# Edge attributes of a graph network summed in 150 fixed runs of 1375 edges, between the pieces of the setup

## The chip, the core and the metric

The kernel runs on one core of one Trainium2 chip. The metric is device time in microseconds (us) of one execution. The kernel before takes 1407.87 us, the median of 3 runs (1405.51 to 1410.8).

A core has five engines, each with its own queue, which run side by side and wait for one another through semaphores: TensorE (PE; its weight loads are PEld), VectorE (DVE), ScalarE (ACT), GpSimd (POOL) and SyncE (SP, which only issues DMA transfers here). A `wait_ge` holds back everything behind it on its engine.

## The reference

6250 nodes with 128 features, 206250 directed edges sorted by their target `dst` (33 for each node in the mean), 64 attributes for each edge. Two graph convolutions with a residual, then a perceptron whose input holds the sum of the attributes over each node's incoming edges:

```python
h = relu(layernorm(x))
deg = segment_sum(ones, dst);  dis = rsqrt(max(deg, 1))      # self loops are added
norm = dis[src] * dis[dst]
for W, b in ((W1, b1), (W2, b2)):
    h = relu(segment_sum((h @ W)[src] * norm[:, None], dst) + b)
x = x + (relu(layernorm(x)) + h) * 0.5
h = relu(layernorm(x))
agg = segment_sum(edge_attr_64, dst)                         # 206250 x 64 -> 6250 x 64
h = concat([h, agg, u[batch]])                               # 128 + 64 + 64
x = x + leaky(leaky(h @ w1 + c1) @ w2 + c2) @ w3 + c3
```

The change concerns `agg`, and with it the setup that finds where each node's edges begin.

## The kernel before

The nodes stand in 49 blocks of 128 (6272 with padding). The program is a sequence of blocks, each of which hands every engine a queue of its own; no engine enters a block before all have left the one ahead.

*Setup* (L165 to L432). The first edge of each node is found by counting: 625 heads (every 330th target) are spread to all partitions by TensorE (`heads_p`), VectorE counts for each of 49 blocks how many heads lie below each node (L320), in seven batches of seven, POOL gathers by these counts the row of 330 targets in question (an indirect DMA for each block, L301), and VectorE counts again within it (L353). From the first edges come the degrees and their inverse roots (`dis`), over a turn on TensorE and round trips through HBM (`first_d`, `group_d`). Between these VectorE takes the node statistics (L330) and codes the edges (`ql`, L343 to L346), ScalarE normalises the nodes (L399), TensorE turns them (L427) and ScalarE stores them (`hT_d`). SyncE issues the loads (L243 to L251), the 6250 rows of `x` in two pieces (L157, L158).

*Attribute stage* (L436 to L620), a block of its own. For each of 98 groups of 64 nodes SyncE reads the group's first edge from `at_i` into a register and loads the 2432 edges from there: attributes `arows` (128 partitions x 19 edges x 64, 608 KB) and targets `adst`. VectorE makes the targets relative (L577, L580) and compares them with 0 to 63 (L584), which gives `ahot`, 128 x 19 x 64. TensorE multiplies, 19 times, the attributes of 128 edges (stationary, 64 columns) by their row of `ahot` (moving, 64 columns), in float32, and sums in PSUM (L543). VectorE adds the sum to `agg` (L568). Seven buffers turn. A count of rounds is read from memory, since a group with more than 2432 edges needs a second one. At the end SyncE stores `agg` to HBM (`agg_d`, L527) and waits for it. In the same block POOL scales the nodes and splits them with ScalarE into two halves of 16 bits, `g_hi` and `g_lo` (L495, L508, L498).

*Aggregations and layers.* Twice, adjacency tiles are made from one-hot products (`win_p`, copied to `adj_all`) and multiplied with `g_hi` and `g_lo`; then the second layer and the perceptron run over 13 pieces of columns, each of which loads its part of `agg_d` among others (L1143).

Of the kernel before, what the change touches and what calls it, by code (L numbers as in the profile page):

```python
# [17 lines left out]
ALU = mybir.AluOpType  # L18
ACT = mybir.ActivationFunctionType
# [6 lines left out]
P = 128  # L26
# [25 lines left out]
AC = 19  # L52
ASLOTS = AC * P
# [8 lines left out]
BIG = 8192.0  # L62
# [5 lines left out]
ROUNDS = -(-E // P) + 1  # L68


def build(nc, x, src, dst, attr, W1, b1, W2, b2, u, w1, c1, w2, c2, w3, c3, out):
    with ExitStack() as top:
# [14 lines left out]
        first_d = scratch("first_d", (NP + P,), F32)  # L87
        group_d = scratch("group_d", (NG + 2,), F32)
# [4 lines left out]
        agg_d = scratch("agg_d", (EF, NP), F32)  # L93
# [5 lines left out]
        gstart = sb("gstart", [P, NG + 2], F32)  # L99
# [5 lines left out]
        g_hi = sb("g_hi", [P, HI, F], F16)  # L105
        g_lo = sb("g_lo", [P, HI, F], F16)
# [3 lines left out]
        W1_sb = sb("W1_sb", [P, F], F32)  # L110
        b1_sb = sb("b1_sb", [P, 1], F32)
# [47 lines left out]

        operand_ctx = top.enter_context(ExitStack())  # L160
        h = sb("h", [P, HI, F], F32, operand_ctx)
        t = sb("h_t", [P, HI, F], F32, operand_ctx)


        with ExitStack() as ph:  # L165
            src_i = sb("src_i", [EPR, EPC], I32, ph)
            dst_i = sb("dst_i", [EPR, EPC], I32, ph)
            hi_i = sb("hi_i", [EPR, EPC], I32, ph)
            ql = sb("ql", [EPR, EPC, 2], F32, ph)
            qlpad = sb("qlpad", [P, PADC * 2], F32, ph)  # L170
            rel = sb("rel", [P, P], F32, ph)
            tgt = sb("tgt", [P, HI], F32, ph)
            heads_i = sb("heads_i", [1, NSR], I32, ph)
            heads = sb("heads", [1, NSR], F32, ph)
            heads_b = sb("heads_b", [P, NSR], I16, ph)
            rows = sb("rows", [P, HI, SR], I32, ph)
            cmp = sb("cmp", [P, 4, NSR], F16, ph)
            cnt = sb("cnt", [P, HI], F32, ph)
            cnt2 = sb("cnt2", [P, HI], F32, ph)
            row_i = sb("row_i", [P, HI], I32, ph)  # L180
            firstT = sb("firstT", [HI, P], F32, ph)
            nextT = sb("nextT", [HI, P], F32, ph)
            disT = sb("disT", [HI, P], F32, ph)
            rootT = sb("rootT", [HI, P], F32, ph)
            tmpT = sb("tmpT", [HI, P], F32, ph)
            groupT = sb("groupT", [HI, P // GN], F32, ph)
            pairT = sb("pairT", [HI, P // PN], F32, ph)
            mxT = sb("mxT", [HI, 1], F32, ph)
            endc = sb("endc", [1, P], F32, ph)
            cap = sb("cap", [1, 2, ROUNDS], F32, ph)  # L190
            len_g = sb("len_g", [1, NG], F32, ph)
            mx = sb("mx", [1, 2], F32, ph)
            rnd = sb("rnd", [1, 2], F32, ph)
            stats = sb("stats1", [P, HI, 6], F32, ph)
            mean_var = sb("mean_var1", [P, HI, 2], F32, ph)
            var, root, tmp, rstd, shift = (sb(f"{n}_x", [P, HI], F32, ph)
                                           for n in ("var", "root", "tmp", "rstd", "shift"))
            heads_p = ps("heads_p", [P, 1024], ph)
            firstT_p = ps("firstT_p", [HI, P], ph)
            dis_p = ps("dis_p", [P, HI], ph)  # L200
            mx_p = ps("mx_p", [1, HI], ph)
            tp = ps("tp1", [P, TB * P], ph)
            hT = sb("hT", [P, 2, TB * P], F32, ph)
            s_h = sem("s_h1", ph)
# [3 lines left out]

            s_edges = sem("s_edges", ph)
            s_iota = sem("s_iota", ph)  # L210
            s_codes = sem("s_codes", ph)
            s_pads = sem("s_pads", ph)
            s_stored = sem("s_stored", ph)
            s_heads = sem("s_heads", ph)
            s_heads_p = sem("s_heads_p", ph)
            s_rows_i = sem("s_rows_i", ph)
            s_rows = [sem(f"s_rows{b}", ph) for b in range(HI // SB)]
            s_first = sem("s_first", ph)
            s_firstT_p = sem("s_firstT_p", ph)
            s_firstT = sem("s_firstT", ph)  # L220
            s_first_d = sem("s_first_d", ph)
            s_next = sem("s_next", ph)
            s_root = sem("s_root", ph)
            s_var = sem("s_var", ph)
            s_mxT = sem("s_mxT", ph)
            s_mx_p = sem("s_mx_p", ph)
            s_disT = sem("s_disT", ph)
            s_dis_p = sem("s_dis_p", ph)
# [3 lines left out]
            s_lnvar = sem("s_lnvar", ph)  # L232
            s_lnroot = sem("s_lnroot", ph)
            s_shift = sem("s_shift", ph)
            s_w = sem("s_w1", ph)
            s_heads_f = sem("s_heads_f", ph)
# [3 lines left out]
            @block.sync  # L240
            def _(sp):
                with nc.allow_non_contiguous_dma(reason="one element of each row, once"):
                    sp.dma_start(heads_i[:, :], dst.rearrange("(a r c) -> a r c", a=1, c=SR)[:, :, 0]  # L243
                                 ).then_inc(s_heads, 16)
                sp.dma_start(dst_i[:, :], dst.rearrange("(p c) -> p c", p=EPR)).then_inc(s_edges, 16)
                sp.dma_start(src_i[:, :], src.rearrange("(p c) -> p c", p=EPR)).then_inc(s_edges, 16)
                sp.wait_ge(s_pad, 1)
                load_nodes(sp, h, s_x)
                sp.dma_start(W1_sb[:, :], W1).then_inc(s_w, 16)
                with nc.allow_non_contiguous_dma(reason="a bias, one element per partition"):  # L250
                    sp.dma_start(b1_sb[:, :], b1.rearrange("(p a) -> p a", a=1)).then_inc(s_w, 16)  # L251

                sp.wait_ge(s_pads, 2)
                sp.wait_ge(s_codes, 1)
                sp.dma_start(ql_d[0:E, :].rearrange("(p c) t -> p (c t)", p=EPR),
                             ql[:, :, :].rearrange("p c t -> p (c t)")).then_inc(s_stored, 16)
                sp.dma_start(ql_d[E:EP, :].rearrange("(p c) t -> p (c t)", p=P), qlpad[:, :]).then_inc(s_stored, 16)

                sp.wait_ge(s_firstT, 1)
                sp.dma_start(first_d[0:NP].rearrange("(p c) -> p c", p=HI), firstT[:, :]).then_inc(s_first_d, 16)  # L260
                sp.dma_start(first_d[NP:NP + P].rearrange("(a c) -> a c", a=1), endc[:, :]).then_inc(s_first_d, 16)
                sp.dma_start(group_d[0:NG].rearrange("(p c) -> p c", p=HI), groupT[:, :]).then_inc(s_first_d, 16)
                sp.dma_start(group_d[NG:NG + 2].rearrange("(a c) -> a c", a=1), endc[:, 0:2]).then_inc(s_first_d, 16)
                sp.wait_ge(s_first_d, 64)
                sp.dma_start(nextT[:, :], first_d[1:NP + 1].rearrange("(p c) -> p c", p=HI)).then_inc(s_next, 16)
                sp.dma_start(gstart[:, :], group_d.rearrange("(a c) -> a c", a=1).to_broadcast([P, NG + 2])
                             ).then_inc(s_next, 16)
                with nc.allow_non_contiguous_dma(reason="every other node's first edge, once"):
                    sp.dma_start(pstart[:, :], first_d[0:NP].rearrange("(b p t) -> p b t", p=TP, t=PN)[:, :, 0]
                                 ).then_inc(s_next, 16)  # L270
                sp.wait_ge(s_disT, 1)
                sp.dma_start(dis_d.rearrange("(p c) -> p c", p=HI), rootT[:, :]).then_inc(s_stored, 16)
                sp.wait_ge(s_next, 48)
                sp.wait_ge(s_w, 32)
                sp.wait_ge(s_stored, 48)

            @block.gpsimd
            def _(pool):
                nc.gpsimd.iota(rel[:, :], [[1, P]], base=0, channel_multiplier=-1,
                               allow_small_or_imprecise_dtypes=True).then_inc(s_iota, 1)  # L280
                nc.gpsimd.iota(tgt[:, :], [[P, HI]], base=0, channel_multiplier=1,
                               allow_small_or_imprecise_dtypes=True).then_inc(s_iota, 1)
                nc.gpsimd.iota(iota_mv[:, :], [[1, HI], [HI, PN]], base=0, channel_multiplier=0,
                               allow_small_or_imprecise_dtypes=True).then_inc(s_iota, 1)
                nc.gpsimd.iota(iota_lo[:, :], [[1, P]], base=0, channel_multiplier=0,
                               allow_small_or_imprecise_dtypes=True).then_inc(s_iota, 1)
                nc.gpsimd.memset(ones[:, :], 1.0).then_inc(s_iota, 1)
                nc.gpsimd.memset(qlpad[:, 0:PADC * 2:2], FAR).then_inc(s_pads, 1)
                nc.gpsimd.memset(qlpad[:, 1:PADC * 2:2], 0.0).then_inc(s_pads, 1)
                nc.gpsimd.iota(cap[:, 0, :], [[P, ROUNDS]], base=0, channel_multiplier=0,  # L290
                               allow_small_or_imprecise_dtypes=True).then_inc(s_iota, 1)
                nc.gpsimd.iota(cap[:, 1, :], [[ASLOTS, ROUNDS]], base=0, channel_multiplier=0,
                               allow_small_or_imprecise_dtypes=True).then_inc(s_iota, 1)
                nc.gpsimd.iota(pcode[:, :], [[MV * TP, FETCHES]], base=0, channel_multiplier=MV,
                               allow_small_or_imprecise_dtypes=True).then_inc(s_iota, 1)
                nc.gpsimd.memset(endc[:, :], float(E)).then_inc(s_iota, 1)

                for k in range(HI):
                    if k % SB == 0:
                        pool.wait_ge(s_rows_i, k // SB + 1)  # L300
# [1152 lines left out]
```

## Time and profile before

| | |
|---|---|
| time of the runs, median (lowest to highest) | 1407.87 us (1405.51 to 1410.8) |
| time of the profiled execution, and its span | 1405.73 us, 1404.0 us |
| PE, PEld, DVE, ACT, POOL busy, share of the span | 78%, 51%, 63%, 35%, 17% |
| TensorE's granted clock, mean | 0.953 |
| DMA | 270.87 MB, 193 GB/s in the mean |
| attribute stage, first to last matmul | 185.1 to 405.0 us |
| first operation of the next block | 416.44 us |

The span runs from the first to the last instruction of the profiled execution; the few microseconds around it belong to the time of the execution. Busy shares are means over stages with different limits. Matmuls overlap in the pipeline, so that the mean duration of one record (223 ns at L543) is more than what one adds to the time; a float32 matmul of this kernel leaves two records.

### The profile page before, as it was taken

Reading aid. Unit: us, or ns where it says so; the run is one execution under the profiler, and the core shown is the slowest. Engines: PE = TensorE matmul, PEld = TensorE weight load, DVE = VectorE, ACT = ScalarE, POOL = GpSimd, SP = SyncE. Lnnn points to the kernel's source line nnn. Section 1 sums busy time; section 2 is a strip of 40 time slices with the busy share of each in tenths; the row PEclk is TensorE's granted clock in tenths of the full one; section 3 lists DMA queues with packets and bytes.
Section 4 is the critical chain, followed back from the end, with each engine's and each line's share of the span. In section 5 each row is a group of like instructions: output and inputs, shape, how many; then the busy total and the mean of one; then the engine's idle time right before and its main releaser. Section 6 shows DMA issues by size and latency. Waiting matters only on the chain. (4 is left out here: it accounts for less than half of the span.)

```text
span 1404.0 us, 31517 instructions
## 1 busy us (share of the span) xinstructions
PE 1100.2 (78%) x10132; PEld 721.0 (51%) x10132; DVE 889.1 (63%) x1543; ACT 492.3 (35%) x1080; POOL 236.0 (17%) x170
## 2 busy tenths in 40 slices
PE   0012079999954879999999999646999999999974
PEld 0001079999953556666666666322444444444432
DVE  7465698888846979999999996350233233222231
ACT  0025100000004868888888887140111212211211
POOL 5710520000004652223323000220000000000000
PEclk9999999999985989999999999887999999999996
DMA  7413178889840455456665446887777777777700
GB/s 194 150 63 112 54 225 295 279 287 283 288 105 23 162 174 167 167 168 217 215 216 185 160 160 204 275 303 234 223 225 232 233 238 241 246 250 247 194 14 11
DMA packets 232032, 270.87 MB, mean 193 GB/s; under 512 B 31146, under 2 KB 202707, under 8 KB 231804
## 3 DMA queue, kind: packets, MB, share of 16 engines
q1 hardware_dynamic: 137400, 173.78, 40.0%
q10 hardware_dynamic: 89904, 81.89, 17.6%
q0 software_dynamic: 4688, 14.70, 3.3%
q8 instruction: 23, 0.38, 0.1%
q14 instruction: 17, 0.13, 0.0%
HBM read 178.73 MB, written 91.61 MB: 193 GB/s over the span
## 5 line engine op out<-in xcount | busy, mean ns | idle before, releaser
L779 ACT CAST adj_all<-win_p 128x392 f32 x784 | 346.7, 497 | 43.8 <-PE win_p L829 22.1
L829 PEld LDWEIGHTS win_p<-mv,st 128*128 128x128 f16 x3136 | 212.6, 100 | 141.1 <-ACT adj_all L779 25.3
L829 PE MATMUL win_p<-mv,st 128*128 128x98 f16 x3136 | 255.0, 211 | 18.1 <-ACT adj_all L779 15.2
L727 DVE TENSOR_TENSOR st<-iota_lo,code 128x2048 f16 x196 | 243.8, 1244 | 28.9 <-PE win_p L829 15.7
L543 PE MATMUL agg_p<-ahot,arows 128*64 128x64 f32 x3724 | 219.8, 223 | 34.5 <-DVE ahot L584 34.5
L1381 PE MATMUL dense_p_b<-adj_all,g_hi 128*128 128x512 f16 (+1 forms) x637 | 231.6, 371 | 19.1 <-SPq L1131 16.3
L844 PE MATMUL dense_p<-adj_all,g_hi 128*128 128x448 f16 x686 | 241.1, 351 | 1.3 <-DVE total L738 0.8
L844 PE MATMUL dense_p<-adj_all,g_lo 128*128 128x448 f16 x686 | 241.7, 352 | 0.0
L543 PEld LDWEIGHTS agg_p<-ahot,arows 128*64 128x64 f32 x3724 | 219.7, 139 | 34.5 <-DVE ahot L584 34.5
L1381 PE MATMUL dense_p_b<-adj_all,g_lo 128*128 128x512 f16 (+1 forms) x637 | 231.3, 370 | 0.0
L727 DVE TENSOR_TENSOR mv<-iota_mv,code 128x1568 f16 x196 | 191.5, 977 | 0.0
L584 DVE TENSOR_TENSOR ahot<-iota_n,arel 128x1216 f32<-128x1216 f32 x98 | 139.7, 1425 | 3.3
L1235 DVE SCALAR_TENSOR_TENSOR a<-z 128x1024 f32<-128x1024 f32 (+1 forms) x26 | 30.3, 1164 | 144.8 <-ACT z L1286 144.8
L768 ACT CAST code<-code_p 128x896 f32 (+1 forms) x14 | 12.7, 906 | 298.8 <-PE code_p L817 279.8
L1381 PEld LDWEIGHTS dense_p_b<-adj_all,g_hi 128*128 128x128 f16 x637 | 62.8, 99 | 98.7 <-issue 19.6
L427 PE MATMUL tp<-ident,h 128*128 128x128 f32 x49 | 13.5, 429 | 114.0 <-ACT h L399 88.5
L1381 PEld LDWEIGHTS dense_p_b<-adj_all,g_lo 128*128 128x128 f16 x637 | 62.9, 99 | 73.7 <-issue 14.1
L1286 ACT ACTIVATE z<-zz_p,c_sb 128x512 f32<-128x512 f32 (+1 forms) x52 | 31.6, 659 | 161.9 <-PE zz_p L1345 94.2
L677 POOL CAST start_i<-start 112x2 int32 (+1 forms) x14 | 50.9, 3636 | 193.1 <-PE code_p L817 192.7
L1169 POOL DMA_DIRECT2D out_dram<-xt x12 | 9.2, 766 | 435.9 <-DVE xt L1242 435.9
L844 PEld LDWEIGHTS dense_p<-adj_all,g_hi 128*128 128x128 f16 x686 | 67.3, 98 | 6.9 <-issue 1.9
L427 PEld LDWEIGHTS tp<-ident,h 128*128 128x128 f32 x49 | 8.8, 216 | 118.8 <-ACT h L399 104.6
(163 smaller groups left out, 984.8 us busy)
## 6 DMA issues: line engine op xcount, KB each, us to landing
adj_d<-adj_all ACTq DMA_DIRECT2D x14, 5488.0 KB, 19.4
adj_all<-adj_d SPq DMA_DIRECT2D x11, 6272.0 KB, 23.6
arows<-in_edge_attr_dram SPq DMA_DIRECT2D x98, 608.0 KB, 3.5
adj_all<-adj_d SPq DMA_DIRECT2D x7, 896.0 KB, 9.9
disb<-dis_d SPq DMA_DIRECT2D x24, 256.0 KB, 4.7
hT_d<-hT ACTq DMA_DIRECT2D x12, 256.0 KB, 2.8
cur<-hT_d SPq DMA_DIRECT2D x12, 256.0 KB, 6.8
h1T_d<-total SPq DMA_DIRECT2D x12, 256.0 KB, 6.7
```

The lines of the kernel that those rows point to most:

```text
L427: ins = nc.tensor.transpose(tp[:, c * P:(c + 1) * P], h[:, k + c, :], ident[:, :])
L543: ins = nc.tensor.matmul(agg_p[k][:, :], rows[:, k, c, :], hot[:, k, c, :], start=(c == 0), stop=(c == AC - 1))
L584: nc.vector.tensor_tensor(hot[:, k, :, :], iota_n[:, :].unsqueeze(1).to_broadcast([P, AC, GN]), arel[:, k, 1, :].unsqueeze(2).to_broadcast ...
L677: nc.gpsimd.tensor_copy(start_i[:, h, :], start[:, bass.ds(i * 4 + 2 * h, 2)]).then_inc(indices, 1)
L727: ins = nc.vector.tensor_tensor(hot[:, bass.ds((b * BG + j) % 2, 1), u, :, :] .rearrange("p a w (n t) -> p (a w) n t", t=2), iota[:, :].re ...
L768: nc.scalar.copy(code[:, bass.ds(b % 2, 1), :, :, :].rearrange("p a t w d -> p (a t w) d"), code_p[:, :, :, :].rearrange("p t k w -> p (t ...
L779: nc.scalar.copy(adj[:, bass.ds(b % 2, 1), :, bass.ds(j * GN + k * WN, WN)] .rearrange("p b h d -> p (b h) d"), win_p[:, k % 4, 0:WP * MV] ...
L829: ins = nc.tensor.matmul(win_p[:, k % 4, 0:WP * MV] .rearrange("p (h c t) -> p h c t", c=WP, t=PN)[:, :, c, :], st[:, odd, k // UW, pair, ...
L844: ins = nc.tensor.matmul(dense_p[:, half, 0:BN], g[:, c, :], adj[:, half, c, :], start=(c == 0 and g is g_hi), stop=(c == HI - 1 and g is ...
L1235: nc.vector.scalar_tensor_tensor(out=a[:, :, 0:w], in0=z[:, :, 0:w], scalar=SLOPE, in1=z[:, :, 0:w], op0=ALU.mult, op1=ALU.max).then_inc(a ...
L1286: ins = nc.scalar.activation(z[:, q, 0:w], zz_p[:, q, 0:w], ACT.Identity, bias=bias[:, q:q + 1])
L1381: ins = nc.tensor.matmul(dense_p[:, h, 0:n * P], g[:, k, :], adj_in[:, h, k, 0:n * P], start=(k == 0 and g is g_hi), stop=(k == HI - 1 and ...
```

## The change

The groups of 64 nodes give way to 150 runs of 1375 consecutive edges (125 partitions x 11). Where a run lies in the edges is fixed; which nodes it covers is not. Each run's targets are made relative to the run's first target once, at the program's start (`arel`, turned by TensorE and copied by ScalarE to `relT`). Three runs are a unit: one load of 1.056 MB, one comparison of 125 x 33 x 48, 33 matmuls with a moving operand of 48 columns into 144 columns of PSUM, and three additions to `agg` at columns that VectorE reads into a register from `base_i`. Five units are a turn, ten turns the whole. A run that spans 48 nodes or more makes another round necessary.

The block of the attribute stage is gone. The units stand between the pieces of the setup: turns 0 to 2 with the counts, 3 and 4 with the node statistics, 5 to 7 with the codes and the recounts, 8 with the degrees, roots and starts; turn 9 stands in the loop over rounds. `agg` stays in SBUF, and the store and the thirteen loads of `agg_d` go. ScalarE issues the loads of `x`, of the edges and the stores; it scales the nodes in ten pieces, and POOL subtracts in ten. The gathered rows have three buffers of seven instead of 49. Degrees come from a matmul that shifts the first edges by one, instead of a round trip. `mv` of the aggregations lies in a part of `adj_all` that is unused there.

The diff, cut to its core:

```diff
-AC = 19
-ASLOTS = AC * P
+AP = 125
+AC = 11
+AE = AP * AC
+AT = E // AE
+AW = 48
+AQ = 3
+AU = 5
+TURNS = AT // (AQ * AU)
+TA, TB_, TC = 3, 5, 8
+SLOT = (0, 1, 2, 0, 1)
...
             @block.sync
+                def load_unit(r, i, k):
+                    n = (r * TURNS + i) * AU + k
+                    gate(sp, s_summed, n + 1)
+                    sp.dma_start(arows[:, k, :, :, :].rearrange("p q c f -> p q (c f)"),
+                                 attr[bass.ds((i * AU + k) * (AQ * AE), AQ * AE), :]
+                                 .rearrange("(q p c) f -> p q (c f)", q=AQ, p=AP)).then_inc(s_loaded[k], 16)
...
             @block.vector
+                def make_hot(r, i, k):
+                    n = (r * TURNS + i) * AU + k
+                    dve.wait_ge(s_summed, n + 4)
+                    nc.vector.tensor_tensor(
+                        hot[:, SLOT[k], :, :], iota_w[:, :].unsqueeze(1).to_broadcast([AP, AQ * AC, AW]),
+                        relT[:, bass.ds((i * AU + k) * AQ, AQ), :].rearrange("p q c -> p (q c)")
+                        .unsqueeze(2).to_broadcast([AP, AQ * AC, AW]), ALU.is_equal).then_inc(s_hot, 1)
+                def add_unit(r, i, k):
+                    n = (r * TURNS + i) * AU + k
+                    at = [dve.value_load(base_i[0:1, bass.ds((i * AU + k) * AQ + q, 1)], min_val=0, max_val=NP)
+                          for q in range(AQ)]
+                    dve.wait_ge(s_summed, n + (AU + 1))
+                    for q in range(AQ):
+                        dve.wait_ge(s_moved, n * AQ + (q + 2 * AQ))
+                        nc.vector.tensor_tensor(agg[:, bass.ds(at[q], AW)], agg[:, bass.ds(at[q], AW)],
+                                                agg_p[0:EF, SLOT[k], q * AW:(q + 1) * AW], ALU.add).then_inc(s_moved, 1)
+                with dve.Fori(0, TA) as i:
+                    unit(i, 0)
+                    count_rows(i * 2 + 1)
+                    unit(i, 1)
+                    unit(i, 2)
+                    count_rows(i * 2 + 2)
+                    unit(i, 3)
+                    unit(i, 4)
...
             @block.scalar
+                act.wait_ge(s_pad, 1)
+                load_nodes(act, h, s_x)
+                act.dma_start(W1_sb[:, :], W1).then_inc(s_w, 16)
...
+                for f, (t, c, n) in enumerate(AFILL):
+                    act.wait_ge(s_aturned, f + 1)
+                    nc.scalar.copy(relT[:, t:AT:2, c:c + n].rearrange("p q c -> p c q"),
+                                   agg_p[0:AP, f % 2, 0:n * AH].rearrange("p (c q) -> p c q", q=AH)
+                                   ).then_inc(s_akept, 1)
...
             @block.tensor
+                def sum_unit(r, i, k):
+                    n = (r * TURNS + i) * AU + k
+                    gate(pe, s_loaded[k], (r * TURNS + i + 1) * 16)
+                    gate(pe, s_hot, n + 1)
+                    gate(pe, s_moved, n * AQ + AQ)
+                    for q in range(AQ):
+                        for c in range(AC):
+                            ins = nc.tensor.matmul(agg_p[0:EF, SLOT[k], q * AW:(q + 1) * AW], arows[:, k, q, c, :],
+                                                   hot[:, SLOT[k], q * AC + c, :], start=(c == 0), stop=(c == AC - 1))
+                    ins.then_inc(s_summed, 1)
...
-                            sp.dma_start(agg[:, h, 0:w], agg_d[:, cols]).then_inc(small_ready[h], 16)
```

SyncE's queue at the program's start, in the kernel before (`heads_i` the heads, `h` the nodes, `W_sb` and `b_sb` the first layer's weights and bias):

```order
L243 DMA heads_i<-in_dst_dram 1x625x1
L245 DMA dst_i<-in_dst_dram 125x1650
L246 DMA src_i<-in_src_dram 125x1650
L157 DMA h<-in_x_dram 128x48x128 [waits s_pad1]
L158 DMA h<-in_x_dram 106x128
L249 DMA W_sb<-in_L_gnn_W_dram 128x128
L251 DMA b_sb<-in_L_gnn_b_dram 128x1
```

ScalarE's queue at the program's start, in the changed kernel (`agg_p` holds the turned relative targets there):

```order
L167 DMA h<-in_x_dram 128x48x128 [waits s_pad1]
L168 DMA h<-in_x_dram 106x128
L560 DMA W_sb<-in_L_gnn_W_dram 128x128
L562 DMA b_sb<-in_L_gnn_b_dram 128x1
L565 ACT_TABLE_LOAD
L565 COPY relT<-agg_p 125x6x75 [waits s_aturned]
L565 COPY relT<-agg_p 125x5x75 [waits s_aturned]
L565 COPY relT<-agg_p 125x6x75 [waits s_aturned]
L565 COPY relT<-agg_p 125x5x75 [waits s_aturned]
L570 DMA dst_i<-in_dst_dram 125x1650 [waits s_heads_p,s_arel]
```

The loads of the nodes have moved from SyncE's queue to the head of ScalarE's, ahead of the four copies that the first comparison waits for; the edges come behind them.

VectorE in the loop of the attribute stage, kernel before (one group; `arel` the relative targets):

```order
L577 ISA
L577 TENSOR_SCALAR arel<-pos,over 128x19
L579 ISA
L580 REGISTER_ALU
L580 SCALAR_TENSOR_TENSOR arel<-adst,gbase,arel 128x19
L583 REGISTER_ALU
L584 TENSOR_TENSOR ahot<-iota_n,arel 128x1216
L567 ISA
L568 ISA
L568 TENSOR_TENSOR agg<-agg,agg_p 64x64
```

VectorE in the straight code of turns 5 to 7 of the changed kernel, one unit and the recount behind it:

```order
L384 TENSOR_TENSOR ahot<-iota_w,relT 125x1584 [waits s_summed]
L392 TENSOR_LOAD base_i
L392 ISA x2
...
L397 ISA [waits s_moved,s_summed]
L397 TENSOR_TENSOR agg<-agg,agg_p 64x48
...
L423 TENSOR_SCALAR cmp,cnt2<-rows,tgt 128x330 [waits s_recounted,s_rows2]
L423 TENSOR_SCALAR cmp,cnt2<-rows,tgt 128x330 x6
```

The two operations that made the targets relative are gone; three register loads stand behind the comparison of the next unit, ahead of the wait for TensorE's sum of this one, and the setup's recount stands behind the additions.

## Rows read from the trace of the kernel before

**Rows 1.** windows of 35 us: busy us (instructions) of each engine, TensorE clock, DMA share, GB/s
```profile
0.00:35.00 35.00, 2.47 (x4) 1.16 (x4) 27.21 (x74) 1.28 (x1) 19.97 (x31) 1.00 0.79 193
...
140.00:175.00 35.00, 0.94 (x4) 0.68 (x3) 22.12 (x24) 5.90 (x3) 20.14 (x7) 1.00 0.17 51
...
245.00:280.00 35.00, 35.00 (x604) 35.00 (x603) 31.31 (x65) 0.00 (x0) 0.00 (x0) 1.00 0.88 284
```

**Rows 2.** lines, 0 to 440 us: operation, shapes, count | busy us, mean ns | idle before
```profile
L543 PE MATMUL agg_p<-ahot,arows 128*64 128x64 f32 x3724 | 219.8, 223 | 34.5 <-DVE ahot L584 34.5
...
L584 DVE TENSOR_TENSOR ahot<-iota_n,arel 128x1216 f32<-128x1216 f32 x98 | 139.7, 1425 | 3.3
...
L320 DVE TENSOR_SCALAR_CACHE_REDUCE cmp<-heads_b,tgt 128x625 f16<-128x625 int16 x49 | 39.1, 861 | 2.6 <-DVE cmp L320 2.6
...
L353 DVE TENSOR_SCALAR_CACHE_REDUCE cmp<-rows,tgt 128x330 f16<-128x330 int32 x49 | 23.5, 551 | 0.0
...
L568 DVE TENSOR_TENSOR agg<-agg,agg_p 64x64 f32 (+1 forms) x98 | 20.4, 208 | 6.2 <-PE agg_p L543 5.9 <-issue 0.3
...
L399 ACT ACTIVATE h<-h,shift_x,rstd_x 128x128 f32<-128x128 f32 x49 | 20.2, 482 | 6.4 <-ACT hT L393 4.7 <-DVE shift_x L339 1.7
...
L427 PE MATMUL tp<-ident,h 128*128 128x128 f32 x49 | 13.5, 429 | 114.0 <-ACT h L399 88.5 <-ACT hT L393 25.5
```

**Rows 3.** timeline at the attribute stage's end: start us, us, engine, line, operation
```profile
405.34 0.21 DVE L606 TENSOR_SCALAR want<-want 128x98 f32<-128x98 f32 x1 [0.16 <-DVE agg L568]
...
405.58 0.59 SPq L527 DMA_DIRECT2D agg_d<-agg  x1
...
407.49 0.16 DVE L620 RECIPROCAL scale<-inv 128x1 f32<-128x1 f32 x1
...
416.44 0.21 POOL L698 COPY start<-pstart 112x28 f32<-112x28 f32 x1 [9.25 <-SPq L634]
```

**Rows 4.** chain that ended last, last layer: start us, us, eight 512-column float32 records
```profile
1008.74 3.43 PE zz_p L1353 x8
```

**Rows 5.** timeline, VectorE between the setup and the attribute stage
```profile
155.40 10.65 DVE L561 CAST at_i<-at_f 1x98 int32<-1x98 f32 x1
...
165.98 0.19 DVE L590 TENSOR_SCALAR over<-want 128x98 f32<-128x98 f32 x1
```

**Rows 6.** timeline, SyncE's queue at the first two groups of the attribute stage
```profile
167.28 0.39 SPq L520 DMA_DIRECT2D arows<-in_edge_attr_dram  x1
...
167.87 0.35 SPq L523 DMA_DIRECT2D adst<-in_dst_dram  x1
...
169.19 0.33 SPq L520 DMA_DIRECT2D arows<-in_edge_attr_dram  x1
```

**Rows 7.** timeline, SyncE's queue at the program's start: x's tail, W1
```profile
4.80 29.99 SPq L158 DMA_DIRECT2D h<-in_x_dram  x1
...
34.83 1.89 SPq L249 DMA_DIRECT2D W_sb<-in_L_gnn_W_dram  x1
```

**Rows 8.** windows: the attribute stage's first 3 us; two stretches of the first aggregation
```profile
185.00:188.00 3.00, 2.89 (x27) 2.90 (x28) 2.86 (x7) 0.00 (x0) 0.00 (x0) 1.00 0.02 5
...
458.00:460.00 2.00, 0.90 (x16) 0.75 (x16) 2.00 (x3) 1.70 (x5) 0.00 (x0) 1.00 0.00 0
...
460.00:462.00 2.00, 1.49 (x16) 1.27 (x16) 2.00 (x3) 1.41 (x4) 0.00 (x0) 0.51 0.00 0
```

**Rows 9.** timeline, VectorE in the setup, 64 to 90 us
```profile
64.44 0.17 DVE L325 TENSOR_SCALAR cnt<-cnt 128x7 f32<-128x7 f32 x1 [9.04 <-remote]
...
68.61 0.29 DVE L330 BATCH_NORM_STATS2 stats<-h 128x6 f32<-128x128 f32 x1 [1.11 <-issue]
...
84.01 5.51 DVE L330 BATCH_NORM_STATS2 stats<-h 128x6 f32<-128x128 f32 x28 [0.40 <-issue]
```

**Rows 10.** timeline, the switch from the setup's block to the attribute block
```profile
147.65 0.21 DVE L380 COPY dis<-dis_p 128x49 f32<-128x49 f32 x1 [0.43 <-PE dis_p L432]
...
149.14 0.17 POOL L485 IOTA pos<- 128x19 f32 x1 [72.21 <-POOLq L165]
```

More of the change, by code:

```diff
@@ L61 @@
 NSR = E // SR
-BIG = 8192.0
 FAR = 1e6
@@ L241, in _ @@
             def _(sp):
-                with nc.allow_non_contiguous_dma(reason="one element of each row, once"):
+                with nc.allow_non_contiguous_dma(reason="one element of each row or tile, once"):
                     sp.dma_start(heads_i[:, :], dst.rearrange("(a r c) -> a r c", a=1, c=SR)[:, :, 0]
                                  ).then_inc(s_heads, 16)
-                sp.dma_start(dst_i[:, :], dst.rearrange("(p c) -> p c", p=EPR)).then_inc(s_edges, 16)
-                sp.dma_start(src_i[:, :], src.rearrange("(p c) -> p c", p=EPR)).then_inc(s_edges, 16)
@@ L247, in _ @@
[L247 to L256, printed above, removed]
@@ L263, in _ @@
[L263 to L270, printed above, removed]
@@ L328, in _ @@
-                dve.wait_ge(s_x, 32)
-                for k in range(HI):
-                    ch.step(nc.vector.bn_stats(stats[:, k, :], h[:, k, :]))
-                ch.wait()
-                for k in range(HI):
-                    ch.step(nc.vector.bn_aggr(mean_var[:, k, :], stats[:, k, :]))
-                ch.wait()
-                nc.vector.tensor_scalar(var[:, :], mean_var[:, :, 1], EPS, None, ALU.add).then_inc(s_lnvar, 1)
-                dve.wait_ge(s_lnroot, 1)
-                inverse_root(ch, rstd[:, :], root[:, :], var[:, :], tmp[:, :])
@@ new lines, in _ @@
+                dve.wait_ge(s_x, 32)
+                for m in range((TB_ - TA) * AU):
+                    unit(TA + m // AU, m % AU)
+                    if m < HI // SB:
+                        for k in range(m * SB, (m + 1) * SB):
+                            ch.step(nc.vector.bn_stats(stats[:, k, :], h[:, k, :]))
+                    if m == HI // SB:
+                        ch.wait()
+                        for k in range(HI):
+                            ch.step(nc.vector.bn_aggr(mean_var[:, k, :], stats[:, k, :]))
+                        ch.wait()
+                        nc.vector.tensor_scalar(var[:, :], mean_var[:, :, 1], EPS, None, ALU.add).then_inc(s_var, 1)
+                    if m == HI // SB + 1:
+                        dve.wait_ge(s_root, 1)
+                        inverse_root(ch, rstd[:, :], root[:, :], var[:, :], tmp[:, :])
+                        nc.vector.scalar_tensor_tensor(out=shift[:, :], in0=mean_var[:, :, 0], scalar=-1.0,
+                                                       in1=rstd[:, :], op0=ALU.mult, op1=ALU.mult).then_inc(s_shift, 1)
@@ new lines, in _ @@
+                with dve.Fori(0, rounds) as r:
+                    start = first_turn(dve, r)
+                    with dve.Fori(start, TURNS) as i:
+                        make_hot(r, i, 0)
+                        for k in range(AU):
+                            if k + 1 < AU:
+                                make_hot(r, i, k + 1)
+                            add_unit(r, i, k)
+                    nc.vector.tensor_scalar(iota_w[:, :], iota_w[:, :], float(AW), None, ALU.add).then_inc(s_turn, 1)
+                    nc.vector.tensor_scalar(base_i[:, :], base_i[:, :], AW, NP, ALU.add, ALU.min).then_inc(s_turn, 1)
+                    gate(dve, s_turn, r * 2 + 2)
@@ new lines, in _ @@
+                act.dma_start(W1_sb[:, :], W1).then_inc(s_w, 16)
+                with nc.allow_non_contiguous_dma(reason="a bias, one element per partition"):
+                    act.dma_start(b1_sb[:, :], b1.rearrange("(p a) -> p a", a=1)).then_inc(s_w, 16)
+                for f, (t, c, n) in enumerate(AFILL):
[3 more added lines that the diff above has]
+                                   ).then_inc(s_akept, 1)
@@ L622, in build @@
+                            sum_unit(r, i, k)
         operand_ctx.close()
```

620 lines of the change are left out of this document (329 added, 291 removed).

## The prediction

> **What bounds the kernel now.** I read the page first, its forty slices: the two aggregations and the last layer keep TensorE at nine tenths and are untouched; what the change touches is the first 416 us. The windows of that part come next [rows 1]. Up to 175 us the setup runs with TensorE almost idle, DMA at 193 GB/s at first and at 51 at the end; then the attribute stage holds TensorE at 35.00 of 35 us, VectorE at 31.31 and DMA at 284 GB/s. So two stages follow each other, the first without TensorE or DMA work to speak of and bound by VectorE and round trips, the second bound by TensorE: 3724 records in 219.8 us are 59.0 ns each, end to end, and 38 of them a group of 64 nodes [rows 2]. The stage's last rows show what hangs on its end: VectorE finishes at 407.5 us, but the next block starts only at 416.44, because SyncE stores the sums (issued at 405.58) and waits for the landing [rows 3]. That 416.44 is the mark that I move; what follows it takes 1404.0 - 416.4 = 987.6 us and is taken as unchanged.
>
> **The change part by part.** The work of a unit (three runs of 1375 edges), from rows of before:
> - TensorE: 33 matmuls, 66 records. The moving operand shrinks from 64 to 48 columns, the stationary stays 64 columns. Two bounds. If columns streamed set the pace: a 512-column record takes 3.43 / 8 = 0.429 us [rows 4], 0.84 ns a column, so 64 columns are 53.6 ns of the 59.0, and 48 would give 45.6 ns, 3.01 us a unit. If the weight load sets it, 59.0 ns stay, 3.89 us. Below and above these I see no reason to go at full clock. I take 3.89: the nearest row is this very record with this very weight [rows 2].
> - The row shows 59.0 ns where both operands have 64 columns, so it can't tell the two apart. The Trainium skill (TensorE: Matmul & The Clock Gate, LDWEIGHTS (loading the stationary operand)) has the load's time follow the stationary columns alone, P / 1.2 ns, 53 ns for 64; its section Back-to-back issue gap says that load and matmul set the spacing together. By the load rule 48 columns save nothing; by its isolated gap, N / 2.4 + 2.5 ns, they would. No run of before shows which.
> - VectorE: one comparison of 1584 instead of 1216 elements, 1.425 x 1584 / 1216 = 1.86 us, and three additions of 0.21 us, chained, so some 0.24 each, 0.72 [rows 2]: 2.58 us. The two small operations per group go. New are three register loads per unit. They are issued behind the next comparison: the register load behind the conversion that POOL held until 166.05 us cost nothing, the next operation started at 165.98 [rows 5], so a load runs beside a busy VectorE. Their cost is between nothing and 3 x 0.7 us (what the loop step with such a load takes over one without: 1.32 against 0.59 us between SyncE's issues [rows 6]); under the 1.86 us comparison I take nothing.
> - DMA: 3 x 1375 x 256 bytes = 1.056 MB; at the 284 GB/s of the old stage [rows 1] 3.72 us. So TensorE 3.89, DMA 3.72 and VectorE 2.58 us: all 50 units alone would be 194 us.
>
> Then where VectorE's setup pieces stand between units:
> - *Start, to 35 us.* The relative numbers are copied by ScalarE, and the order puts ScalarE's copies behind its load of x. That load's second piece blocked SyncE's queue from 4.80 to 34.8 us in before, with the weights' 1.89 us behind it [rows 7]. Now x (3.2 MB) goes first on its queue, but beside 0.8 MB of destinations and five units (5.3 MB) on SyncE's. Alone, at 193 GB/s, 17 us; last of all 9.3 MB, 48 us. I take ScalarE free at 30, weights and bias by 32.4, four copies and two sets of transposes: first comparison at 35 us; both ends give 22 and 50.
> - *Turns 0 to 2* (15 units, six of seven counting batches). A batch is 7 x 39.1 / 49 = 5.6 us plus two small links, 6.1 us [rows 2]. VectorE: 5 x 2.58 + 12.2 = 25.1 us a turn. Two of the five units run under a batch, three at TensorE's 3.89 instead of 2.58 us: 29 us. TensorE stands idle in each batch for about 6.1 + 0.72 + 1.86 - 3.89 = 4.8 us. Rows show it working at the lower clock after an idle stretch: 27 records in the first 2.89 us, 107 ns each against 59.0 in the mean (though the clock column says 1.00 there); and later, for the same 16 records, 0.90 us at a grant of 1.00 and 1.49 us at 0.51 [rows 8]. I add 4 us a turn: 33 x 3 = 99, to 134 us.
> - *Turns 3 and 4* (10 units, node statistics): 49 statistics at 5.51 / 28 = 0.20 us [rows 9], 1.4 beside each of seven units: 2.58 + 1.4 = 4.0 each, then 5 us of aggregates and root: 45, to 179 us.
> - *Turns 5 to 7* (15 units, codes 4.9 us, 49 recounts at 23.5 / 49 = 0.48 us [rows 2], 28 of 49 gathers, 13 batches of transposes). VectorE 2.58 + (4.9 + 23.5) / 15 = 4.5 us a unit; TensorE 3.89 and, four in each of 13 units, transposes of 13.5 / 49 = 0.28 us (half at full clock, so 0.8 in between) [rows 2], 4.7; DMA 15 x 3.72 = 56 us, and gathers 4.7, codes 1.7 and nodes 3.2 MB, 34 us at the same rate, 90, less five units already fetched, 71, 4.8 a unit. Three engines within 7%; with their jitter I take 5.1: 76, to 255 us.
> - *Turn 8*, with the degrees, roots and starts between its units: 5 x 3.89 + 3: 22, to 277. *Turn 9*: the wait for the starts, a fresh comparison, 5 x 3.89: 25, to 302 us. The scale's chain, 2 us (405.34 to 407.65 before) [rows 3]: 304.
> - ScalarE beside it: the operand's ten pieces, 49 scalings like the 49 of L399, 20.2 us [rows 2], and ten copies, an estimated 10: some 30 us from about 263, to 293. That hides behind turn 9; were turn 9 faster, this would be next. POOL's ten differences run there too. In before a small conversion took VectorE 10.65 us, beside POOL's scaling of all 49 blocks [rows 5]; so up to 11 us, 1.1 a piece, can fall on VectorE, which has 1.3 us free per unit there: 0 to 5, taken as 0.
> - In the Trainium skill (SBUF — State Buffer, SBUF: two separate sides) such a pair shares one port that is held for a whole instruction, which speaks against ten differences beside comparisons; the row agrees with its 10.65 us.
> - *End.* No store is waited for: the block switches 1.3 us after the last engine (147.86 to 149.14 us between the old blocks) [rows 10]. Next block at 305.5 instead of 416.4: 111 us less. In the last layer thirteen loads of the sums go, 0.5 us of SyncE issue each, mostly beside TensorE: 1 us, between 0 and 6.
>
> Sum: 1405.7 (the profiled execution; its span is 1404.0) - 111 - 1 = 1293.7, and the median of the runs is 2.1 above that execution: 1295.
>
> **The rivals.**
> - *Columns set TensorE's pace* (3.01 us a unit) and no clock is lost: turns 0 to 2 lose 3 x (3 x 0.88 + 4) = 20 us, turns 8 and 9 another 9: 1266; with ScalarE free at 17 us, 1253. For it: the column arithmetic reproduces 59.0 ns within 5.4. Against: DMA's 3.72 us a unit remains.
> - *The half clock holds for half of the units*: 25 x 3.89 = 97 us more where TensorE is alone, less where VectorE covers: some 60, 1355. For it: the clock's fall at 460 us, between groups of matmuls [rows 8]. Against: in the old stage continuous work brought it up, and the mean of its 3724 records is 59.0 ns. Over the whole stage it would be 50 x 7.8 + 35 + 3, next block at 428 us: 1420.
> - *VectorE starves on its issue, slower than before.* While the gathers ran, from 64 us on, VectorE's operations came 1.40 us apart (1.11 idle, 0.29 busy) and one waited 9.04 us, with no engine or transfer named as the cause; the same statistics ran at 0.20 us from 84.01 on [rows 9]. If that belongs to the gathers, it now falls into turns 5 to 7, on an engine with 60 + 102 operations there: 162 x 1.40 = 227 us instead of 76, 1295 + 151 = 1446. It decides from a spacing of 1.15 us (the 111 us that are won). Against: until 44 us the counts ran beside gathers at 0.80 us each.
> - *The window of 48 nodes is too narrow*, and the stage repeats: 50 x 3.89 = 195 us more, 1490. In the inputs as drawn the widest run spans 44 nodes (at 33 edges a node a run has 41.7), so one round does.
>
> **How the numbers follow.** Forecast, between 1270 and 1325 (ScalarE free early or late, DMA slower in turns 5 to 7): 0.69. Columns set the pace: 0.15, 1250 to 1270. Half clock for half of the units: 0.07; for all: 0.02. Starved issue: 0.06, of which half is a partial one below 1400. Second round: 0.01. Range 1250 to 1345: the first two cases and the lighter part of the third. A change under 0.5% (7 us) can't be told from none here: faster 0.93, within 0.5% 0.02, slower 0.05.
>
> **What would show it.** The first comparison of a unit near 35 us, behind the copies that end when ScalarE's load of x is issued; 66 records in 3.9 us (not 3.0) in turns 8 and 9; TensorE's granted clock at 1.00 from turn 3 on and below it in turns 0 to 2; VectorE without nameless gaps in turns 5 to 7; POOL's first row of the next block near 305 us and no SyncE store before it. The forecast is wrong if that last mark lies beyond 360 us or before 260, or if the rest of the span isn't 987 us.

## The result and the profile after: slower, 1521.95 us

The changed kernel takes 1521.95 us (median of 10 runs, 1512.49 to 1534.51) against 1408.1 us of the kernel before (10 runs beside it): 1.081 times the time, with a 95% interval of 1.0771 to 1.0846. The forecast was 1295 us and faster. The profiled execution took 1517.93 us, with a span of 1516.2 us.

I compared the two traces stage by stage. The slices of the page come first: TensorE's busy tenths and the share of the 16 DMA engines, 40 equal slices of 37.9 us.

```profile
PE   3378887975887738799999999965699999999984
...
DMA  6333333354433104446654665479767888767810
```

From the second slice to the twelfth DMA stands at three to five tenths, where the old stage had 0.88 [rows 1]. In this part TensorE's busy share swings between 0.3 and 0.9. The next view is of two stretches (columns as in [rows 1]): one in turns 0 to 2, and the last turn.

```profile
140.00:175.00 35.00, 31.12 (x287) 30.60 (x286) 18.34 (x42) 0.00 (x0) 0.00 (x0) 1.00 0.32 129
485.00:520.00 35.00, 35.00 (x330) 34.99 (x329) 10.02 (x16) 4.84 (x12) 5.90 (x4) 1.00 0.19 73
```

Two things can be read here. DMA runs at a share of 0.32, as much as 5.1 of 16 engines, and at 129 GB/s. And in the last turn TensorE works without a gap, yet issues 330 records in 35.00 us, 106 ns each, where the old stage issued 604 in the same time. The DMA view of 140 to 175 us (the share in 40 slices of it, in tenths, then the queue's packets, MB and share) shows that nothing else to speak of was under way, and that the loads never paused:

```profile
DMA  3333333333333333333333333333333333333333
...
q1 hardware_dynamic: 1621, 4.51, 32.3%
```

4.51 MB in 35 us are 4.3 units' loads: a unit's 1.056 MB at 129 GB/s take 8.2 us, against the 3.72 us of the forecast. The groups of the page (busy, mean of one, idle time ahead and what ended it) show TensorE's part:

```profile
L643 PE MATMUL agg_p<-ahot,arows 125*64 125x48 f32 x3300 | 361.5, 307 | 112.7 <-DMA arows<-in_edge_attr_dram 79.5
L397 DVE TENSOR_TENSOR agg<-agg,agg_p 64x48 f32 x150 | 29.6, 197 | 286.0 <-PE agg_p L643 256.5
```

3300 records in 361.5 busy us are 109.5 ns each, not 59.0 [rows 2], and TensorE waited another 79.5 us for loads. VectorE, the bound of the old setup, now waits 256.5 us for TensorE. The last rows of the stage (start, us, engine, line) give the mark of the forecast:

```profile
484.75 35.41 PE L643 MATMUL agg_p<-ahot,arows 125*64 125x48 f32 x330 [6.50 <-DVE ahot L384]
```

```profile
520.40 0.85 DVE L397 TENSOR_TENSOR agg<-agg,agg_p 64x48 f32 x3 [6.18 <-PE agg_p L643]
...
523.25 0.16 DVE L554 RECIPROCAL scale<-inv 128x1 f32<-128x1 f32 x1
528.17 0.21 POOL L794 COPY start<-pstart 112x28 f32<-112x28 f32 x1 [5.21 <-SPq L729]
```

The next block's first row on POOL is at 528.17 us, before at 416.44 [rows 3]: 111.7 us later, and the execution is 1517.93 - 1405.73 = 112.2 us longer. All of the loss lies ahead of this mark. What follows it takes 1516.2 - 528.2 = 988.0 us, as forecast (987).

So there were two suspects, and the trace of the change alone can't say what each is worth, since the loads hide a slow TensorE and a slow TensorE hides the loads.

### The profile page after: what moved, and what is told of

Its sections match the earlier page's. It is cut to its first block and busy times, and to the rows that moved or that the text cites. A ratio compares the mean times of both kernels' runs of the same rounds, so it can differ in the third digit from the quotient of the medians.

```text
span 1516.2 us, 29933 instructions
## 1 busy us (share of the span) xinstructions
PE 1251.9 (83%) x9738; PEld 865.4 (57%) x9739; DVE 787.9 (52%) x1352; ACT 516.1 (34%) x1144; POOL 239.3 (16%) x177
## 5 line engine op out<-in xcount | busy, mean ns | idle before, releaser
L643 PE MATMUL agg_p<-ahot,arows 125*64 125x48 f32 x3300 | 361.5, 307 | 112.7 <-DMA arows<-in_edge_attr_dram 79.5
L643 PEld LDWEIGHTS agg_p<-ahot,arows 125*64 125x64 f32 x3300 | 355.5, 226 | 122.0 <-issue 121.8
L925 PEld LDWEIGHTS win_p<-adj_all,st 128*128 128x128 f16 x3136 | 214.7, 101 | 141.8 <-ACT adj_all L875 25.8
L925 PE MATMUL win_p<-adj_all,st 128*128 128x98 f16 x3136 | 257.4, 212 | 18.2 <-ACT adj_all L875 16.0
L823 DVE TENSOR_TENSOR adj_all<-iota_mv,code 128x1568 f16 x196 | 191.7, 978 | 0.0
L397 DVE TENSOR_TENSOR agg<-agg,agg_p 64x48 f32 x150 | 29.6, 197 | 286.0 <-PE agg_p L643 256.5
L362 POOL DMA_INDIRECT rows<-in_dst_dram,row_i x49 | 57.4, 1171 | 328.2 <-DVE cmp L423 256.0
L384 DVE TENSOR_TENSOR ahot<-iota_w,relT 125x1584 f32<-125x1584 f32 x50 | 91.5, 1832 | 3.4 <-issue 2.9
```

What stands on the lines that cost most here:

```text
L362: nc.gpsimd.indirect_dma_start(out=rows[:, k % (RB * SB), :], out_offset=None, in_=dst.rearrange("(r c) -> r c", c=SR), in_offset=bass.Ind ...
L384: nc.vector.tensor_tensor(hot[:, SLOT[k], :, :], iota_w[:, :].unsqueeze(1).to_broadcast([AP, AQ * AC, AW]), relT[:, bass.ds((i * AU + k) * ...
L643: ins = nc.tensor.matmul(agg_p[0:EF, SLOT[k], q * AW:(q + 1) * AW], arows[:, k, q, c, :], hot[:, SLOT[k], q * AC + c, :], start=(c == 0), ...
L823: ins = nc.vector.tensor_tensor(hot[:, bass.ds((b * BG + j) % 2, 1), u, :, :] .rearrange("p a w (n t) -> p (a w) n t", t=2), iota[:, :].re ...
L925: ins = nc.tensor.matmul(win_p[:, k % 4, 0:WP * MV] .rearrange("p (h c t) -> p h c t", c=WP, t=PN)[:, :, c, :], st[:, odd, k // UW, pair, ...
```

## The experiments

Theory A: a load of 125 partitions runs on 5 of 16 DMA engines, and TensorE stays at its lower clock in these matmuls; each alone takes the gain. The diffs are cut to their core, with `...` for what is left out. The rivals: the loads alone, the clock alone, and a clock that has nothing to do with the matmul's shape. Ratios are to runs of the kernel before beside them (1410 us), with 95% intervals.

**Two transfers for a unit**

```diff
-sp.dma_start(arows[:, k, ...], unit).then_inc(s_loaded[k], 16)
+for a, b in ((0, 112), (112, AP)):
+    sp.dma_start(arows[a:b, k, ...], unit[a:b]).then_inc(s_loaded[k], 16)
```

> The changed kernel with each unit's load issued as two transfers, partitions 0 to 111 and 112 to 124; nothing else. Theory A (two causes, each alone enough to take the gain: the load of 125 partitions runs on 5 of 16 DMA engines, and TensorE stays at its lower clock with a 48-column moving operand): the loads no longer bound, DMA share in 140 to 175 us well above 0.32, but a unit still takes 66 records of 107 ns, 7.1 us; 50 of them, 35 us of start and 15 us of setup between them put the next block near 425 us instead of 525, and the kernel at 1405 to 1430 us. Rival B (the loads alone): 3.9 us a unit, TensorE at 59 ns as soon as it works without waiting, 1290 to 1340 us. Rival C (the clock alone, or the shape of the load doesn't matter): within 10 us of the changed kernel, 1510 to 1530 us, DMA share 0.32 as before.

Measured: 1438.02 us, ratio 1.0212 (1.0172 to 1.0253), the next block at 443.9 us. 84 us come back, but the kernel is still slower than before. Its windows:

```profile
35.00:70.00 35.00, 24.46 (x226) 24.04 (x224) 21.06 (x48) 0.00 (x0) 15.12 (x13) 1.00 0.96 225
175.00:210.00 35.00, 35.00 (x331) 35.00 (x330) 18.10 (x56) 0.00 (x0) 0.00 (x0) 1.00 0.59 149
...
405.00:435.00 30.00, 30.00 (x284) 30.00 (x284) 7.74 (x15) 1.22 (x4) 1.80 (x2) 0.50 0.01 1
```

DMA now reaches a share of 0.96, and later idles for TensorE, which issues 331 records in 35 us. In the last row the clock column has a recorded value: 0.50, the 1.2 GHz level, with 284 records in 30 us, 106 ns. That is the pace of 43 of the 50 units, also where the column says 1.00; the column first leaves 1.00 at 273 us, so ahead of that the pace is the evidence and not the column. But seven units, between 246 and 312 us, were faster in whole or in part, four of them throughout. The first of these stands behind four transposes (start, us, engine, line):

```profile
245.04 1.10 PE L660 MATMUL tp<-ident,h 128*128 128x128 f32 x4
246.07 4.05 PE L645 MATMUL agg_p<-ahot,arows 125*64 125x48 f32 x66
```

66 records of the same 125 rows by 48 columns in 4.05 us are 61 ns each. The shape can thus run at the fast pace, and one execution has it at both: 61 ns ahead of the recorded fall of the clock, and 106 where 0.50 is recorded. That is what speaks for the clock, and against an operand that is slow in itself. Rival B (loads alone) falls; theory A stands in the main, 8 us above its range.

**64 moving columns, loads as they were**

```diff
-agg_p[0:EF, SLOT[k], q * AW:(q + 1) * AW], arows[:, k, q, c, :], hot[:, SLOT[k], q * AC + c, :]
+agg_p[0:EF, SLOT[k], q * 64:(q + 1) * 64], arows[:, k, q, c, :], hot_all[:, at:at + 64]   # 16 columns on
```

> The changed kernel with 64 moving columns in each matmul instead of 48: the operand reads the next row's first 16 columns, and those 16 columns of the product are dropped; the loads are as they were. Theory A: the loads still bound at 129 GB/s, 8.2 us a unit, so 1485 to 1520 us, with DMA share 0.32; but where TensorE works without a gap (the last turn, where 330 records took 35.4 us) its records come down from 107 to about 59 ns, and that turn to some 20 us. Rival C (the clock alone): 1290 to 1340 us. Rival D (the clock has nothing to do with the columns, and TensorE is at its lower level because it waited before): records of 107 ns throughout, the last turn too, within 7 us of the changed kernel.

Measured: 1523.34 us, ratio 1.0827 (1.077 to 1.0883): within 7 us of the changed kernel, as rival D had it, and 3 us above theory A's range. But the records did change:

```profile
L647 PE MATMUL agg_p<-ahot,arows 125*64 125x64 f32 x3300 | 277.8, 266 | 207.5 <-DMA arows<-in_edge_attr_dram 186.1
```

TensorE is busy for 277.8 us instead of 361.5, and waits for loads 186.1 us instead of 79.5: what it gains, it waits. Rival C (the clock alone) falls, and so does rival D, whose records stay at 107 ns. The last turn did not come to 20 us as I had expected, because the loads were still arriving in it.

**Both edits**

> Both edits: two transfers a unit and 64 moving columns. Theory A: what the prediction had, 3.9 us a unit where TensorE is alone, DMA near 284 GB/s, next block at 300 to 340 us, 1290 to 1330 us. Rival B (loads alone): the same as with two transfers and 48 columns. Rival D (TensorE's clock has another cause): 107 ns a record, 1405 to 1430 us. If neither cause is what I think: over 1480 us.

Measured: 1358.58 us, ratio 0.9634 (0.9591 to 0.9678): 163 us less than the changed kernel, and faster than before. The two edits give 84 us and nothing alone, and 163 us together. Here are two of its windows, its last turn, and its matmuls:

```profile
140.00:175.00 35.00, 28.06 (x429) 27.73 (x428) 26.41 (x70) 0.00 (x0) 0.00 (x0) 0.90 0.74 192
...
355.00:360.00 5.00, 5.00 (x89) 5.00 (x88) 2.77 (x6) 0.00 (x0) 0.00 (x0) 1.00 0.02 3
```

```profile
340.01 22.10 PE L649 MATMUL agg_p<-ahot,arows 125*64 125x64 f32 x330 [5.79 <-DVE ahot L388]
```

```profile
L649 PE MATMUL agg_p<-ahot,arows 125*64 125x64 f32 x3300 | 234.9, 240 | 83.2 <-DVE ahot L388 39.1
```

From 140 to 175 us, where the changed kernel moved 129 GB/s, it is 192, with times in between in which the loads wait for TensorE. The 330 records of the last turn take 22.10 us instead of 35.41; in it 89 records in 5 us are at full clock (a stretch counts the records cut by its edges, so they are nearer 59 than 56 ns); over the stage the mean is 71 ns. With 1358.6 it stays 64 us above the forecast: theory A names the two large causes, but its 1290 to 1330 us was missed too.

**The kernel before with 48 moving columns**

```diff
-nc.tensor.matmul(agg_p[k][:, :], rows[:, k, c, :], hot[:, k, c, :],
+nc.tensor.matmul(agg_p[k][:, 0:48], rows[:, k, c, :], hot[:, k, c, 0:48],
```

> The kernel before with 48 of the 64 moving columns in the attribute stage, and additions of 48 (the sums of the last 16 nodes of each group are left out). Theory A (TensorE stays at its lower clock with 48 moving columns): 38 records of 107 ns are 4.07 us a group, 98 of them 399 us instead of 220, so 1575 to 1600 us. Rival (columns set the pace): 45.6 ns a record, the stage bound by VectorE at 2.0 us a group or DMA, 1385 to 1408 us. Rival D (the weights set the pace at full clock): 59 ns, 1400 to 1415 us.

Measured: 1408.17 us, ratio 0.9991 (0.9975 to 1.0006). So my theory of the columns was incomplete: 48 columns came up to full clock there.

```profile
188.00:189.00 1.00, 1.00 (x12) 1.00 (x12) 0.93 (x3) 0.00 (x0) 0.00 (x0) 1.00 0.00 0
189.00:190.00 1.00, 1.00 (x20) 1.00 (x19) 1.00 (x3) 0.00 (x0) 0.00 (x0) 1.00 0.56 68
```

A stretch counts every record that it cuts, and the records overlap, so 12 in 1 us are some 107 ns apart and 20 are 59: the pace changes at 189 us, and from then on it is that of 64 columns. At full clock 48 columns take as long as 64. What else was different in the changed kernel? Its matmuls have 125 rows, these 128.

**The kernel before with 125 rows and 48 columns**

```diff
-nc.tensor.matmul(agg_p[k][:, :], rows[:, k, c, :], hot[:, k, c, :],
+nc.tensor.matmul(agg_p[k][:, 0:48], rows[0:125, k, c, :], hot[0:125, k, c, 0:48],
```

> The kernel before with 125 of 128 rows and 48 of 64 moving columns in the attribute stage's matmuls, additions of 48; the loads stay at 128 partitions (left out: the edges in three partitions of each group, and 16 nodes of each group). With 48 columns and 128 rows its records came down from 107 to 59 ns after the first 4.8 us of the stage; in the changed kernel records of 125 rows and 48 columns stayed at 107 ns through 35 us without a gap. Theory R (the 125 rows, together with the 48 columns, keep TensorE at its lower clock): 107 ns throughout, 4.07 us a group, 1575 to 1600 us. Theory S (something else of the changed stage: 22 matmul records to a sum instead of 38, its place among other work, what ran before it): 59 ns, 1400 to 1415 us.

Measured: 1585.54 us, ratio 1.1247 (1.1215 to 1.128). Three rows fewer, and the stage takes nearly twice as long. The groups of this kernel and of the one with 128 rows, the latter first:

```profile
L543 PE MATMUL agg_p<-ahot,arows 128*64 128x48 f32 x3724 | 219.6, 223 | 34.5 <-DVE ahot L584 34.5
```

```profile
L543 PE MATMUL agg_p<-ahot,arows 125*64 125x48 f32 x3724 | 397.5, 307 | 34.5 <-DVE ahot L584 34.5
```

397.5 us for 3724 records are 106.7 ns each, with TensorE busy without a gap. The clock column records no change in this stage, so the level is read from the pace, which is the one recorded at 0.50 with two transfers. A stream of 125 rows by 48 columns leaves TensorE at the lower level; 128 by 48, and 125 by 64 (the kernel with both edits), don't.

**The kernel before with loads of 125 partitions**

```diff
-sp.dma_start(rows[:, k, :, :], attr[bass.ds(at, ASLOTS), :]...p=P)
+sp.dma_start(rows[0:125, k, :, :], attr[bass.ds(at, 125 * AC), :]...p=125)     # matmuls over 125 rows
```

> The kernel before with the attribute loads and matmuls on 125 partitions instead of 128, 64 columns (left out: the edges in three partitions of each group). If a load of 125 partitions runs on 5 of 16 DMA engines: share 0.32 plus what the destinations' small loads add, 129 GB/s, 0.608 MB a group in 4.7 us, 98 groups in 461 us instead of 220, 1630 to 1660 us; TensorE's records still at 59 ns in bursts or, if it falls to its lower clock in the waits, 107 ns without effect on the time. If the partitions of a load make no difference: 1400 to 1415 us.

Measured: 1635.01 us, ratio 1.1598 (1.1522 to 1.1675).

```profile
350.00:385.00 35.00, 23.43 (x282) 22.36 (x283) 15.58 (x30) 0.00 (x0) 0.00 (x0) 0.78 0.34 132
```

The share is 0.34 instead of 0.88, and the rate 132 instead of 284 GB/s [rows 1], where each transfer carries 2% less: the partitions of the load alone do it. The stage took 98 groups of some 4.6 us, as theory A had it.

**128 rows in the changed kernel.** Two transfers a unit, and three rows more in each matmul, with 48 columns and then with 64:

```diff
+sp.dma_start(arows[AP:P, ...], attr[0:(P - AP) * AU * AQ * AC, :]...)    # once, at the start
+ch.link(nc.vector.memset(hot_all[96:P, :], 0.0))                         # and matmuls over P rows
```

> The changed kernel with two transfers a unit and matmuls over 128 rows and 48 columns: the three rows more hold attributes loaded once at the start, against zeros in the moving operand, so they add nothing. Theory R (in the kernel before, 128 rows by 48 columns came up to 59 ns and 125 by 48 stayed at 107): records of 59 ns wherever TensorE works without a gap, 1350 to 1375 us, like 125 rows by 64 columns (1358.6). Rival (rows of zeros don't count, or it is not the rows in this kernel): 107 ns throughout, 1430 to 1445 us, like the two transfers alone (1438.0).

> Two transfers a unit and matmuls over 128 rows and 64 columns (the three rows more as zeros in the moving operand). If 64 columns already do all that the clock asks for: within 7 us of 1358.6. If more work in each record brings the clock back sooner after each of VectorE's setup pieces: some of the 40 us that the records take above 59.0 ns each (234.9 us busy against 3300 x 59.0 = 194.7) come back, 1325 to 1350 us.

Measured: 1371.4 us, ratio 0.9732 (0.9663 to 0.9801), with 48 columns; 1363.84 us, 0.9692 (0.9657 to 0.9727), with 64. The matmuls of the first:

```profile
L652 PE MATMUL agg_p<-ahot,arows 128*64 128x48 f32 x3300 | 236.0, 240 | 81.3 <-DVE ahot L391 49.3 <-issue 16.5 <-DVE agg L404 11.1
```

The three rows, though multiplied by zeros, do what the 16 columns did (236.0 against 234.9 us busy), and both together do little more (231.0). The times are 13 and 5 us above that of both edits; in these two kernels TensorE first waits 23.6 and 23.8 us for the load of the three rows, and the first unit starts 4 to 5 us later (at 37.1 and 36.4 us, against 32.1). So rows as well as columns count, in either kernel; the faster units with two transfers show that the shape alone does not settle it.

**VectorE's batches cut in two**, on top of both edits:

```diff
 unit(i, 0)
-count_rows(i * 2 + 1)
+count_rows(i * 2 + 1, range(0, 3))
 unit(i, 1)
+count_rows(i * 2 + 1, range(3, SB))
 unit(i, 2)
```

> Two transfers a unit, 125 rows by 64 columns, and VectorE's counting batches cut in two (3 and 4 rows) with a unit between them, the recounting batches likewise (4 and 3). With whole batches TensorE waited 39.1 us for a unit's comparison, in 8 waits of up to 6.1 us. A half batch of counts is 3 x 0.79 to 4 x 0.79 + 0.6 us, with comparison and additions 4.8 to 6.2 us against TensorE's 3.9: waits of 0.9 to 2.3 us instead of 4.8, 10 to 15 us less over six batches, and, if TensorE's clock falls less often, up to 15 us more: 1330 to 1350 us. If the round trips (rows gathered, loads) set those turns and not the batches: within 7 us of 1358.6.

Measured: 1341.78 us, ratio 0.9516 (0.9475 to 0.9557), the best kernel of this study. TensorE's waits in the two (total, times, longest), with whole batches and then with halves:

```profile
PE agg_p L649 <- DVE ahot L388: 39.1, 8, 6.1
PE agg_p L649 <- DMA arows<-in_edge_attr_dram: 17.0, 2, 9.8
PE agg_p L649 <- issue: 15.0, 22, 1.5
```

```profile
PE agg_p L654 <- DVE ahot L388: 21.2, 7, 5.4
PE agg_p L654 <- DMA arows<-in_edge_attr_dram: 19.3, 2, 10.0
...
PE agg_p L654 <- issue: 4.6, 14, 0.5
```

17.9 us of waits for the comparison go, the matmuls' busy time falls from 234.9 to 225.8 us, and the time by 17 us. The waits for loads stay. The range was met, but not by the forecast sum alone: 10.4 us of waits go, too, for which the profile names no cause (`issue`), and which the expectation didn't have; and two new waits of 6 to 7 us stand among the later matmuls.

## Why the prediction was wrong, by its own steps

- **The DMA term failed**: "3 x 1375 x 256 bytes = 1.056 MB; at the 284 GB/s of the old stage [rows 1] 3.72 us". A rate was carried from loads of 128 partitions [rows 1] to loads of 125. Measured: 129 GB/s, 8.2 us a unit; the two experiments on loads show that the partitions alone do it. The Trainium skill (DMA: Bandwidth & Descriptors, Why a DMA increments its semaphore by 16 and not by 1) has the rule: a transfer uses the largest number of engines up to 16 that divides the slowest dimension of both its sides, which for 125 is 5 and for 112 is 16. The share of 0.32 (5.1 of 16) agrees. The rule spoke against this change, and the prediction left it out.
- **The TensorE term failed too**: "the stationary stays 64 columns ... 59.0 ns stay, 3.89 us". At full clock that is right, the upper of its two bounds: with 48 columns the kernel before is the same within 0.3%. But the 50 units took 361.5 us, 7.2 us each, at the lower clock. The bounds were taken "at full clock", and the clock was bounded only by waits, not by the shape of the matmul.
- **The rival of the half clock** was named and set aside: "in the old stage continuous work brought it up". That was work of 128 rows by 64 columns; the last turn shows 35.41 us of continuous work that brought nothing up. Its price "over the whole stage", next block at 428 us and 1420 us, had a chance of 0.02; with the loads mended it came to 443.9 and 1438. The Trainium skill (TensorE: Matmul & The Clock Gate, What's actually happening) ties the clock to how busy TensorE has been of late; the runs with 125 rows by 48 columns, busy without a gap at 106.7 ns a record, don't agree with that if busy means without a gap, and here the measurement decides.
- **The other rivals**: columns set no pace (1408.17 us with 48). VectorE's issue was not starved: 256.5 us of its waits are for TensorE, and 7.0 us ahead of the additions have no named cause. (With both edits it was TensorE that starved so, as the last point says.) The mechanism of a late SyncE store is gone as said, but the switch took 4.8 us (523.4 to 528.2, behind SyncE) and not 1.3 [rows 10].
- **Right**: VectorE's 2.58 us a unit (comparison 1.83 us, three additions 0.85); register loads that cost little (the waits of `issue` ahead of the additions are 7.0 us in all); one round; 988 us behind the mark. The start was near, by a path of its own: the first comparison began at 27.90 us (forecast 35), and the first matmul then waited 5.6 us for its load, to 32.65.
- **What was also too small** shows in the kernel with both edits, which is what I had forecast: 1358.6 against 1295, its next block at 370.1 us against 305.5. Counted by its records in stretches of 5 us, turns 0 to 2 end near 155 us (134 forecast), 3 and 4 take 46 (45), 5 to 7 some 104 (76), 8 and 9 some 57 (47). Part of it is the clock after each gap: I added 4 us a turn for three turns, 12 us, and the records took 234.9 - 3300 x 0.059 = 40 us more than at full clock. In turns 0 to 2 the loads held TensorE twice, 7.2 and 9.8 us; from 35 to 70 us DMA was full, with gathers and nodes beside the loads:

```profile
35.00:70.00 35.00, 18.97 (x239) 18.62 (x238) 20.10 (x48) 0.00 (x0) 15.84 (x14) 0.75 0.97 224
```

In turns 5 to 7 two units took 17.8 and 13.7 us instead of 4.0, which is some 23 of the 28 us lost there. Their records came a few at a time, with gaps of 0.2 to 1.5 us and no named cause (the 15.0 us of `issue` above), while POOL's 28 gathers ran (222 to 242 and 256 to 276 us). The prediction had such starving for VectorE alone. That the gathers cause it is not shown. Cutting the batches took back 17 us.

## What to carry to other kernels

A transfer's rate belongs to its shape: before a rate is carried to another load, see whether the number of partitions is the same, and look at the share of the DMA engines: an even 0.32 in every slice gave it away here. A pace of TensorE belongs to a clock level as well as to an operand size, so a smaller matmul can cost more, and a few idle rows or columns can be the cheaper form. When two limits lie near each other, an experiment that lifts one alone shows too little (here 0 and 84 us, together 163): lift both before a cause is dismissed.

## What the runs showed of the hardware

- A load of 125 partitions moved 129 to 132 GB/s at a share of 0.32 to 0.34; the same unit as 112 and 13 partitions 192 GB/s at 0.74, waits for TensorE included; 128 partitions 284 GB/s at 0.88.
- A stream of float32 matmuls with 64 stationary columns ran, without a gap, at 59.0 ns a record with 128 rows by 64 or 48 columns, at about the same with 125 by 64, and at 106.7 ns with 125 by 48, through 397.5 us. Between transposes of 128 by 128, 125 by 48 also ran at 61 ns for some units of one run. Which property of the shape the clock follows was not taken further.
- At full clock 48 and 64 moving columns have the same pace (219.6 and 219.8 us for 3724 records).
- The clock column of a window read 1.00 up to the first recorded change, at 273 us with two transfers, also where the pace was that of 0.50 (331 records in 35 us).
- With both edits, DMA nearly full and gathers running, TensorE's records came a few at a time in two units (17.8 and 13.7 us instead of 4.0); the cause is open.
